# A transformer layer on eight cores: projection in steps 2 to 6, an earlier start of the output projection, and a last tile in two halves

**Trace summary.** One profiled execution on the slowest core, in us unless ns is written; L12 is line 12 of the kernel. 1 busy time (PEld: TensorE's weight loads), 2 busy tenths in 40 slices (PEclk: granted clock), 3 DMA queues, 4 the chain that ended last, 5 costly groups with the idle time before them and its releaser, 6 DMA issues.

```text
span 2948.5 us, 40976 instructions; the slowest of 8 cores (2944.5 to 2948.5 us)
## 1 busy us (share of the span) xinstructions
PE 2857.0 (97%) x16028; PEld 1423.7 (48%) x16352; DVE 835.0 (28%) x1358; ACT 831.4 (28%) x772; POOL 167.7 (6%) x320
## 2 busy tenths in 40 slices
PE   6989999999998999999999999999999999999999
PEld 2436665666665444444444444444444444444444
DVE  4425556565553567301001001001001001001001
ACT  4427777777777111200100100100100100100100
POOL 1000000000000000000000000000000000000000
PEclk9999999999999999999999999999999999999999
DMA  9200000000005469444444444469544444444465
GB/s 247 73 8 16 9 16 9 16 15 9 16 9 147 76 135 222 72 79 76 74 79 72 79 79 77 75 135 229 93 78 77 74 79 78 74 78 78 73 113 129
DMA packets 61673, 233.83 MB, mean 79 GB/s; under 512 B 6832, under 2 KB 7088, under 8 KB 59440
## 3 DMA queue, kind: packets, MB, share of 16 engines
q0 software_dynamic: 44928, 163.60, 35.1%
q1 hardware_dynamic: 13824, 58.73, 5.9%
q10 hardware_dynamic: 2736, 8.86, 0.8%
HBM read 369.57 MB, written 25.17 MB: 134 GB/s over the span
## 4 chain that ended last, share of the span: by engine, by line
PE 93%; DVE 2%; issue 2%; DMA 1%; ACT 1%; DVEq 0%; SPq 0%; ACTq 0%
PE psD L1241 30%; PE psSS L1262 15%; PE psS L1262 15%; PE psD L1111 7%; PE pv L852 7%; PE sc L813 7%; PE psQ L830 6%; PE psk L464 2%; PE psvt L480 2%; DMA xst<-x_t 1%; ACT pr L918 1%; PE psN L359 1%; DVE pr L932 1%; PE psT L869 1%; DVE xn L658 0%
## 5 line engine op out<-in xcount | busy, mean ns | idle before, releaser
L1241 PE MATMUL psD<-xb,w_bf 128*128 128x512 bf16 x4016 | 881.1, 379 | 4.2
L1241 PEld LDWEIGHTS psD<-xb,w_bf 128*128 128x128 bf16 x4096 | 400.4, 98 | 484.0 <-issue 0.6
L1280 ACT ACTIVATE hblk<-psD,small_s 128x1024 bf16<-128x1024 f32 x128 | 142.5, 1113 | 1504.4 <-PE psD L1241 1504.3
L1262 PE MATMUL psS<-hblk,w_bf 128*128 128x512 bf16 x2006 | 449.8, 379 | 2.2
L1262 PE MATMUL psSS<-hblk,w_bf 128*128 128x512 bf16 x2006 | 449.8, 379 | 2.2
L852 PEld LDWEIGHTS pv<-v,pr 128*128 128x128 bf16 x4096 | 271.2, 97 | 123.7 <-issue 22.8
L852 PE MATMUL pv<-v,pr 128*128 128x129 bf16 x4096 | 320.5, 220 | 10.2 <-DVE on L966 9.7
L1262 PEld LDWEIGHTS psS<-hblk,w_bf 128*128 128x128 bf16 x2048 | 200.2, 98 | 241.8
L1262 PEld LDWEIGHTS psSS<-hblk,w_bf 128*128 128x128 bf16 x2048 | 200.1, 98 | 241.9
L918 ACT ACTIVATE pr<-sc,up_b 128x1024 bf16<-128x1024 f32 x256 | 282.1, 1113 | 109.0 <-PE sc L813 90.0
L1305 DVE TENSOR_TENSOR r1acc<-psS,r1acc 128x1024 f32<-128x1024 f32 x48 | 58.8, 1225 | 885.2 <-PE psS L1262 885.2
(11 more groups left out here) (99 smaller groups left out, 1175.1 us busy)
## 6 DMA issues: line engine op xcount, KB each, us to landing
w_bf<-p_t POOLq DMA_DIRECT2D x256, 512.0 KB, 5.1
xst<-x_t SPq DMA_DIRECT2D x16, 1024.0 KB, 14.1
w_bf<-wo_t POOLq DMA_DIRECT2D x32, 512.0 KB, 5.2
outT<-r1b SPq DMA_DIRECT2D x32, 512.0 KB, 7.2
w_bf<-wq_t POOLq DMA_DIRECT2D x16, 512.0 KB, 5.3
r1acc<-xT SPq DMA_DIRECT2D x16, 512.0 KB, 17.4
r1b<-xT SPq DMA_DIRECT2D x16, 512.0 KB, 8.4
r1T<-r1b ACTq DMA_DIRECT2D x16, 512.0 KB, 8.2
```

Source lines behind the costliest of these rows:

```text
L1241: last = t.matmul(psh[n % 2][:, ns * 512:(ns + 1) * 512], tile(w)[:, c * 128:(c + 1) * 128], xn2_cols(hf, c, ns), start=(c == 0), stop=(c ...
L1262: last = t.matmul(pso2[n % 2][:, ns * 512:(ns + 1) * 512], tile(w)[:, hc * 128:(hc + 1) * 128], hblk[:, o:o + 512], start=(hc == 0), stop= ...
L1280: a.activation(hblk[:, hc * TH:(hc + 1) * TH], psh[n % 2][:], AF.Gelu, bias=b1f[:, k:k + 1]).then_inc(h_gelu)
```

**Starting point.**

| quantity | value |
|---|---|
| time, median of 3 runs | 2951.76 us (2951.15 to 2954.69) |
| the profiled execution's own time | 2950.07 us |
| its span, slowest core | 2948.5 us |
| TensorE busy | 2857.0 us, 97% of the span |
| VectorE, ScalarE busy | 835.0 us, 831.4 us, 28% each |
| TensorE share of the chain that ended last | 93% |

**Computes.**

```python
# x: 2048 x 2048 on each core, 16 heads of 128, 4 key/value heads
x = x + attention(layernorm(x))     # q, k turned by cos/sin; softmax over ALL keys
...
    mask = jnp.tril(jnp.ones((T, T), dtype=scores.dtype))
    scores = scores + mask          # a key at or before the query gets +1
    p = softmax(scores); out = p @ v
    return out @ wo.T + bo
x = x + ffn(layernorm(x))           # 2048 -> 8192, gelu, -> 2048
```

**Change tried.** The projection's 16 matmuls lie in steps 2 to 6. In block 0 the mask of step 1 is written behind the rows of the unit before. The transposes of the last unit stand behind the first tile of the output projection, which waits only for the columns of the units it reads; the banks of `psT` and `psN` are moved to the other end of PSUM. The last output tile is computed, added and stored in two halves of 512 columns.

```diff
-        with nc.psum_tensor("psT", [128, 1024], BF16) as psT:
+        with nc.psum_tensor("psT", [128, 1024], BF16, side="right") as psT:
...
-        psN = psX.enter_context(nc.psum_tensor("psN", [128, 512], F32))
+        psN = psX.enter_context(nc.psum_tensor("psN", [128, 512], F32,
+                                               side="right"))
...
-        FILL = [0, 0, 3, 4, 3, 2, 2, 2]
+        FILL = [0, 0, 3, 5, 3, 3, 2, 0]
...
                     if p == 0 and u >= 2:
-                        turn(u - 2)
-                    if p > 2 and u + PRE < NU:
+                        turn(t, u - 2)
+                    if p > 2 and FILL[p] > 0 and u + PRE < NU:
                         project(u, p)
...
-                turn(NU - 1)
...
                     if p == LAG - 1 and u >= 1:
                         rows_out(u - 1)
-                    if g < STEPS and mixed(g):
+
+
+                    if p == 2 and b == 0 and g < STEPS:
+                        mask(g - 1)
+                    if g < STEPS and mixed(g) and not (p == 1 and b == 0):
                         mask(g)
...
-            t.wait_ge(att_out, NU)
+
+            t.wait_ge(att_out, NU - 2)
             for n in range(NWO):
                 hf, i = divmod(n, NC_)
                 w = W_O + n
+                if n == 1:
+                    turn(t, NU - 1)
+                if n == NC_:
+                    t.wait_ge(att_out, NU)
                 tile_in(t, w)
...
+                        if n == N_LAST:
+
+                            for ns in range(2):
+                                for hc in range(HB):
+                                    o = hc * TH + ns * 512
+                                    last = t.matmul(
+                                        pso2[n % 2][:, ns * 512:
+                                                    (ns + 1) * 512],
+                                        tile(w)[:, hc * 128:(hc + 1) * 128],
+                                        hblk[:, o:o + 512],
+                                        start=(hc == 0), stop=(hc == HB - 1))
+                                last.then_inc(o_half)
+                            continue
...
-            o_sum(v, 2 * NHB * NC_ - 1)
+            k, cols = 2 * NC_ - 1, (NC_ - 1) * TH
+            v.wait_ge(o_st[k % 3], 16 * (k // 3))
+            for ns in range(2):
+                sl = slice(ns * 512, (ns + 1) * 512)
+                v.wait_ge(o_half, ns + 1)
+                v.scalar_tensor_tensor(
+                    out=r1b[k % 3][:, sl], in0=pso2[N_LAST % 2][:, sl],
+                    scalar=b2f[:, NC_ - 1:NC_],
+                    in1=r1acc[:, cols + ns * 512:cols + (ns + 1) * 512],
+                    op0=ALU.add, op1=ALU.add).then_inc(o_acc)
...
+                if k == 2 * NC_ - 1:
+                    for ns in range(2):
+                        t0 = TH + ns * 512
+                        sync.wait_ge(o_acc, N_LAST + 1 + ns)
+                        sync.dma_start(
+                            out=outT[i * 128:(i + 1) * 128, t0:t0 + 512],
+                            in_=r1b[k % 3][:, ns * 512:(ns + 1) * 512]
+                        ).then_inc(o_end[ns], 16)
+                    continue
```

More of the change, by code:

```diff
@@ L799, in build_nc, with turn @@
             psQ = psC.enter_context(nc.psum_tensor("psQ", [128, 512], F32))
+            def turn(t, u):
+                t.wait_ge(pv_norm, 2 * u + 2)
+                if u >= 1:
+                    t.wait_ge(att_out, u)
+                t.wait_ge(nrm_max, norms_before[min(u + 2, NU)])
+                for qt in range(4):
+                    last = t.transpose(psT[:, qt * 128:(qt + 1) * 128],
+                                       on[u % 2][:, qt * 128:
+                                                 (qt + 1) * 128], ident[:])
+                last.then_inc(onT_mm)
             @block.tensor
@@ L861, in values @@
                         last.then_inc(pv_mm)
[L863 to L872, removed]
                 t.wait_ge(pre_out, NPRE)
@@ L1030, in build_nc @@
         o_acc = sem("o_acc")
+        N_LAST = 2 * NHB * NC_ - 1
+        o_half = sem("o_half")
+        o_end = [sem("o_end0"), sem("o_end1")]
         o_st = [sem(f"o_st{i}") for i in range(3)]
@@ L1344, in _ @@
             for k in range(3):
-                sync.wait_ge(o_st[k], 16 * ((2 * NC_ - 1 - k) // 3 + 1))
+                sync.wait_ge(o_st[k], 16 * ((2 * NC_ - 2 - k) // 3 + 1))
+            for ns in range(2):
+                sync.wait_ge(o_end[ns], 16)
     return nc
```

**Outcome.** Run time stayed within half a per cent, down by 0.3%.

| quantity | before | after |
|---|---|---|
| time, median of eight runs | 2952.73 us | 2944.54 us |
| ratio, 95% interval | | 0.997 (0.9958 to 0.9981) |
| span of the profiled execution | 2948.5 us | 2942.4 us |
| TensorE busy | 2857.0 us | 2856.0 us |

The kernel became faster by 8.2 us, within 5.6 and 12.4 us by the interval.

A forecast was written before the change was run, and what follows sets the result against it. It took TensorE to bound the attention stage. Net 0.26 us 14 times (3.6 us), 3.0 us at attention's end and 1.1 us at the kernel's end sum to 7.7 us: forecast 2944.2 us, range 2940.5 to 2948.5.

The forecast's parts named there:

- the values' wait goes: Block 3 to block 0: moved mask and one matmul more, 0.64 + 0.22 us, remove 0.69 us lost before the values.
- the two ends: End of attention and end of kernel: the earlier output projection and the halved last tile together give 4.1 us.
- Two matmuls more ahead of scores 6 and 7 cost 0.43 us: Scores 6 and 7, then exponentials, masks and the rotation step 2 waits for, come 0.43 us later, 14 times.
- The projection's earlier end brings nothing where step 2 waits: Step 2's projection waits 0.64 us in 14 places; the rotation stays behind step 7's mask, so earlier input gains nothing.
- The output projection starts earlier: End of attention: the 3.2 us gap before the output projection falls to 0.2 us for late transposes, 3.0 us gained.
- The last tile in two halves: Kernel's end: VectorE's 1.28 us becomes about 0.67 and the last store is half as large, 1.1 us together.
- The opposite case: In attention, values still wait while the rotation comes 0.43 us later: 6.0 us cost against 4.1 gained, giving 2953.7 us.

**Why the prediction was right, and where its terms were off.**

The prediction was 2944.2 us, faster; measured were 2944.54 us. Its way is right: the values' wait goes, the new spread takes part of that back, and the two ends give the rest. That it came within 0.4 us is partly luck. It counted from 2951.76 us, where the median of eight runs was 2952.73, and 7.7 us less than 2951.76 is 2944.1 and not 2944.2; and its terms miss by up to 0.8 us in both directions.

The main cause of the gain is an order on VectorE. A unit here is 512 queries of a head in 8 steps; a head has four, blocks 0 to 3, and "scores 6" are those of step 6. Where a head's last unit meets the next head's first, TensorE's value matmuls waited for the finished rows of the unit before, and these stood behind two masks of 0.64 us each. Putting the second mask behind the rows shortens the block 0 unit from 12.64 to 12.04 us, 14 times; a kernel with that mask and the two shorter ends took 2934.75 us against 2950.0 (ratio 0.9948), 10.6 us below a kernel with the two ends alone, and its attention was 9.1 us shorter on most cores. The two ends by themselves gave 4.7 us (ratio 0.9983), 4.2 by their rows. The new spread of the projection takes most of the mask's gain back: with it attention took 715.8 us, without it 709.7; put in without the mask, beside the two ends, it left the kernel at 2949.5 us against 2950.0.

- **The values' wait goes.** Predicted from the starts in the timeline: 0.32 and 0.37 us in front of the two halves of the values, together 0.69, gone by the moved mask and one matmul more. Right: after the change the values start where five matmuls end, and the block 0 unit fell from 12.64 to 11.91 us, 0.73. The idle times that the profile lists at this place, 0.17 and 0.22 us, would have given little over half of it, since an idle time there is counted from a matmul's modelled end, 0.38 us after its start, while the next could start after 0.216. The Trainium skill says of this, in "Perfetto Trace Analysis", section "Tensor Engine Instruction (MATMUL, LD_WEIGHTS)", that the end time of TensorE's records is estimated and not observed. The rows here fit that: records of 0.38 us follow each other at 0.216.
- **Two matmuls more ahead of scores 6 and 7 cost 0.43 us.** Right in kind, a little small. The exponentials, VectorE's mask, the largest norm behind that mask and the rotation all came later. The prediction looked for the cost at the rotation, which step 2's projection waits for; it shows at the transposes, which wait for the largest norm and started 0.71 us late where it had been 0.29: 0.42. The block 3 unit grew by 0.49, from 11.32 to 11.81 us; the other 0.07 is as much as units of block 1 lost. With five matmuls in step 3 and the old 12 and 14 ahead of scores 6 and 7 the block 3 unit stayed at 11.31.
- **Two terms were missing.** The new spread also makes the units of block 1 longer by 0.07 us and of block 2 by 0.02. So a head loses 0.49 + 0.09 = 0.58 against the 0.73 gained: 0.15 net where 0.26 was said, 2.1 us over 14 heads. The last head's block 0, which has no projection beside it, gains 0.69 from the mask (9.48 to 8.79 us). Together that is 2.8, and attention as a whole went from 718.6 to 715.8 us, 2.8 where 3.6 was said.
- **The projection's earlier end brings nothing where step 2 waits.** Right: that wait was 8.9 us in 14 before and is 8.9 us in 14 after, since the rotation still follows the mask of step 7 in VectorE's order.
- **The output projection starts earlier.** Predicted 3.0 us after 0.2 for the late transposes. From the start of attention's last eight value matmuls to that of the output projection it was 3.67 us and is 0.67; of these 3.0 us the transposes, now behind the first tile, take 0.22, so 2.8.
- **The last tile in two halves.** Predicted 1.1 us, for a shorter last operation of VectorE and a smaller store. The time from VectorE's last start to the end of the span went from 4.29 to 3.26 us, 1.0; its half tile took 0.75 us, not 0.67. Besides, that start came 0.42 us sooner after the tile's first matmul (7.60 to 7.18 us), for a reason that stays open: 1.45 us in all.

The terms as traced sum to some 7.0 us. The timed difference is 8.2 us with an interval from 5.6 to 12.4, so the remaining 1.2 us cannot be told from the spread between runs. The opposite case, that the values go on waiting while the rotation comes later, is what the kernel with the new spread and the old masks shows; it needs the mask left where it was.

**What to carry to other kernels.**

When an engine that is 28% busy holds up one that is 97% busy, read the order of its work at the place of the wait: a piece that is wanted late (here a mask) ahead of one that is wanted now (the rows) cost nearly its full length each time here, 0.60 of 0.64 us, and to swap them was worth more than to move the waiting engine's own work about. Before spreading filler work differently, count how much of it stands ahead of each product that another engine needs; a spread with two matmuls more ahead of scores 6 and 7 cost 6 of the 9 us that the mask had won. Take waits of TensorE from the starts of its instructions and the spacing of the matmuls before them, not from the listed idle time: here 0.69 us stood behind 0.39 listed, and a wait of 0.29 us was not listed at all.

**What had not been expected of the hardware.**

With no projection in steps 7, 0 and 1, ScalarE becomes the limit for a moment even though it is 28% busy over the span. The timeline of the whole change, at a unit without masks at its start (block 3):

```profile
394.03 3.12 ACT L918 ACTIVATE pr<-sc,low_b 128x1024 bf16<-128x1024 f32 x3
...
394.75 0.62 PE L864 MATMUL pv<-v,pr 128*128 128x129 bf16 x8
...
395.28 0.59 PE L825 MATMUL sc<-qbuf,kbuf 128*128 128x512 bf16 x2
```

The exponential that begins at 394.03 takes 1.11 us and ends at about 395.14; the scores that need its buffer begin at 395.28, though the eight values from 394.75 end, at 0.056 us each, at 395.20. This 0.08 us fits the 0.07 us by which units of block 1 grew in both kernels with the new spread, and with two matmuls back in step 7 such a unit took 11.04 us as before. That this wait is the cause of all of it was read from the trace and not tried by itself.
